# Two sides of a fused attention and channel-mix kernel: earlier release of one matmul group, and probability-times-value matmuls padded to 128 columns

### What does this kernel compute?

```python
# attention: Q and K from a Poincare-ball layer, V linear; 16 heads of 64
scores = einsum('bhqd,bhkd->bhqk', Qh, Kh) / sqrt(64)
out = einsum('bhqk,bhkd->bhqd', softmax(scores), Vh)
x = x + layernorm(out)
# channel mix, on y = layernorm(x)
y_prev = concatenate([zeros, y[:, :-1, :]], axis=1)
xr = mu_r * y + (1 - mu_r) * y_prev
xk = mu_k * y + (1 - mu_k) * y_prev
r = sigmoid(xr @ W_r.T)
out = r * (square(relu(xk @ W_k.T)) @ W_v.T)
x = x + layernorm(out)
```

### Which lines change?

It does two things. In `emit_bndD` the small fix-ups of the first token of each tile, which ran after both mixes, now run behind each mix, and the sigmoid branch's matmuls wait for the end of the first mix (`mix_r`) instead of the end of both. In the attention the probability matmuls take 128 stationary columns instead of 65 and write 128 PSUM partitions; the columns behind the 65 are whatever lies there (the next columns of V, or 64 columns of padding), and partitions 65 to 127 of the result are not read.

```diff
-    vsl = pool.alloc(2 * 16 * 130, BF16)
+    vsl = pool.alloc(2 * (16 * 130 + 64), BF16)
...
-            for dst, mu, mum1 in [(xr_fm, "mur", "murm1"),
-                                  (xk_fm, "muk", "mukm1")]:
+            for dst, mu, mum1, key in [(xr_fm, "mur", "murm1", "mix_r"),
+                                       (xk_fm, "muk", "mukm1", "mix")]:
...
-            for dst, mum1 in [(xr_fm, "murm1"), (xk_fm, "mukm1")]:
-                d4 = dst.rearrange("p (tt c i) -> p tt c i", tt=4, c=NCH)
                 b0 = d4[:, 0:1, :, 0:1].squeeze(3).squeeze(1)
...
                 tk_mix = V(lambda v, b3=b3: v.tensor_add(b3, dv24, b3),
                            inc=1)
+                cy[key] = tk_mix
...
-                        waits=[cy["mix"], tk_wset, pu[dc % 2]],
+                        waits=[cy["mix_r"], tk_wset, pu[dc % 2]],
...
-                vof = sl * 2080 + c * 130
+                vof = sl * 2144 + c * 130
                 T(lambda t, c=c, po=po, vof=vof: t.matmul(
-                    p_attA[0:65, :], vsl[:, vof:vof + 65],
+                    p_attA[:, :], vsl[:, vof:vof + 128],
                     PT[:, po:po + 512],
...
-                    p_attB[0:65, :], vsl[:, vof + 65:vof + 130],
+                    p_attB[:, :], vsl[:, vof + 65:vof + 193],
                     PT[:, po + 512:po + 1024],
```

More of the change, by code:

```diff
@@ L755, in build_nc @@
             "x2c": [None, None],
-            "mix": None, "v2": None, "ffn_pu": [None, None],
+            "mix": None, "mix_r": None, "v2": None,
+            "ffn_pu": [None, None],
             "of_free": None, "odma": [None, None], "rfree": None,
@@ L858, in emit_bndD @@
             x1n4 = x1n_fm.rearrange("p (tt c i) -> p tt c i", tt=4, c=NCH)
+            dv8 = dump.bitcast(F32)[:, 0:8]
+            dv24 = dump.bitcast(F32)[:, 8:32].rearrange(
+                "p (a b) -> p a b", a=3)
             tk_mix = None
-            for dst, mu, mum1 in [(xr_fm, "mur", "murm1"),
-                                  (xk_fm, "muk", "mukm1")]:
+            for dst, mu, mum1, key in [(xr_fm, "mur", "murm1", "mix_r"),
+                                       (xk_fm, "muk", "mukm1", "mix")]:
                 d4 = dst.rearrange("p (tt c i) -> p tt c i", tt=4, c=NCH)
@@ L875, in emit_bndD @@
                         ALU.mult, ALU.add), inc=1)
-            dv8 = dump.bitcast(F32)[:, 0:8]
-            dv24 = dump.bitcast(F32)[:, 8:32].rearrange(
-                "p (a b) -> p a b", a=3)
-            for dst, mum1 in [(xr_fm, "murm1"), (xk_fm, "mukm1")]:
-                d4 = dst.rearrange("p (tt c i) -> p tt c i", tt=4, c=NCH)
                 b0 = d4[:, 0:1, :, 0:1].squeeze(3).squeeze(1)
@@ L1026, in emit_loads @@
                 tk = Y(lambda y, pr=pr, sl=sl: y.dma_start(
-                    out=vsl[:, sl * 2080:(sl + 1) * 2080].rearrange(
+                    out=vsl[:, sl * 2144:sl * 2144 + 2080].rearrange(
                         "p (k x) -> p k x", k=16),
```

### What did one profiled run look like?

The page is one execution under the profiler, slowest core; times in us unless marked ns, Lnnn a source line. Parts: engine busy times, 40 slices in busy tenths (PEclk is TensorE's granted clock), DMA queues, the critical chain, the costliest instruction groups (busy, mean ns, idle before and its releaser), DMA issues.

```text
span 3345.8 us, 27915 instructions; the slowest of 8 cores (3334.9 to 3345.8 us)
## 1 busy us (share of the span) xinstructions
PE 1841.8 (55%) x7343; PEld 573.4 (17%) x7360; DVE 1453.6 (43%) x2455; ACT 1684.9 (50%) x1721; POOL 162.9 (5%) x256
## 2 busy tenths in 40 slices
PE   0363452377687687681506453426776867777504
PEld 0121120011121121120202121101111212212101
DVE  2255554211634626536425555540135364364363
ACT  0153655477657657651102643655776575674501
POOL 0001001000000000000000011010000000000000
PEclk9986676688898898896757776767888988989857
DMA  5512114422404314311062122063232142241211
GB/s 77 115 51 55 41 32 84 97 63 63 95 15 108 95 27 96 80 28 51 13 138 57 48 60 51 9 118 75 65 83 68 42 108 54 56 119 29 65 25 38
DMA packets 325786, 217.10 MB, mean 65 GB/s; under 512 B 276224, under 2 KB 284544, under 8 KB 325632
## 3 DMA queue, kind: packets, MB, share of 16 engines
q1 hardware_dynamic: 287488, 109.87, 15.2%
q0 software_dynamic: 38144, 105.45, 13.1%
HBM read 169.03 MB, written 42.21 MB: 63 GB/s over the span
## 4 chain that ended last, share of the span: by engine, by line
ACT 31%; DVE 26%; PE 24%; issue 7%; DMA 7%; SPq 3%; DVEq 1%; ACTq 1%; POOL 0%; POOLq 0%; another core or an unknown queue 0%
ACT pool L1102 17%; PE psc L946 3%; PE psc L682 3%; DVE pool L870 3%; PE psc L645 3%; PE psc L926 3%; PE p_attA L1046 3%; DVE dump L371 2%; DVE dump L368 2%; PE psc L1077 2%; PE p_attB L1054 2%; ACT pool L537 2%; ACT pool L540 2%; ACT pool L510 2%; DMA w_sb<-wvT 2%
## 5 line engine op out<-in xcount | busy, mean ns | idle before, releaser
L1102 ACT ACTIVATE pool<-psc 128x1024 bf16<-128x1024 f32 x1024 | 1048.9, 1024 | 526.1 <-PE psc L1084 449.7
L1046 PE MATMUL p_attA<-pool 128*65 128x512 bf16 x1024 | 433.0, 423 | 395.1 <-ACT pool L1102 199.0
L1077 PE MATMUL psc<-pool 64*128 64x512 bf16 x1024 | 421.3, 422 | 47.3 <-DMA pool<-s_vaug 47.3
L1054 PE MATMUL p_attB<-pool 128*65 128x512 bf16 x1024 | 431.1, 421 | 0.0
L1084 PE MATMUL psc<-pool 64*128 64x512 bf16 x1024 | 421.4, 422 | 0.0
L1107 DVE CAST pool<-p_attA 1x512 bf16<-1x512 f32 x64 | 43.8, 685 | 778.4 <-PE p_attB L1054 757.4
L682 PE MATMUL psc<-w_sb,pool 128*128 128x512 bf16 x500 | 137.5, 437 | 288.6 <-DVE pool L697 287.7
L905 PE MATMUL psc<-pool,w_sb 128*128 128x512 bf16 x512 | 132.7, 416 | 247.4 <-DVE smc L893 239.2
L1046 PEld LDWEIGHTS p_attA<-pool 128*65 128x65 bf16 x1024 | 114.9, 112 | 721.4 <-issue 721.4
L461 PE MATMUL psc<-dump,ones_bf 128*128 128x512 bf16 x59 | 30.7, 538 | 285.1 <-DVE dump L455 285.1
L1077 PEld LDWEIGHTS psc<-pool 64*128 64x128 bf16 x1024 | 91.4, 94 | 513.3 <-issue 513.3
(11 more groups left out here) (129 smaller groups left out, 2397.6 us busy)
## 6 DMA issues: line engine op xcount, KB each, us to landing
pool<-s_vaug SPq DMA_DIRECT2D x64, 520.0 KB, 5.5
pool<-s_kfm SPq DMA_DIRECT2D x64, 512.0 KB, 3.4
pool<-x POOLq DMA_DIRECT2D x8, 2048.0 KB, 9.7
pool<-x POOLq DMA_DIRECT2D x32, 512.0 KB, 4.1
out<-pool POOLq DMA_DIRECT2D x32, 512.0 KB, 3.0
s_vaug<-pool POOLq DMA_DIRECT2D x32, 260.0 KB, 2.5
s_qfm<-pool POOLq DMA_DIRECT2D x32, 256.0 KB, 4.7
s_kfm<-pool POOLq DMA_DIRECT2D x32, 256.0 KB, 4.6
```

The costliest lines, as they stand in the source:

```text
L1046: T(lambda t, c=c, po=po, vof=vof: t.matmul(p_attA[0:65, :], vsl[:, vof:vof + 65], PT[:, po:po + 512], start=(c == 0), stop=(c == 15), ski ...
L1054: tk = T(lambda t, c=c, po=po, vof=vof: t.matmul(p_attB[0:65, :], vsl[:, vof + 65:vof + 130], PT[:, po + 512:po + 1024], start=(c == 0), s ...
L1077: T(lambda t, kof=kof, qof=qof, reg=reg: t.matmul(psc[:, reg:reg + 512], Ksl[0:64, kof:kof + 128], Qsl[0:64, qof:qof + QB], start=True, st ...
L1102: lambda s, reg=reg, po=po: s.activation(PT[:, po:po + 1024], psc[:, reg:reg + 1024], AF.Exp, scale=0.125),
```

### What were the times without the change?

| | |
|---|---|
| time, median of 3 runs | 3343.28 us |
| the profiled execution's time | 3347.45 us |
| its span | 3345.8 us |
| TensorE matmul busy | 1841.8 us (55%) |
| ScalarE busy | 1684.9 us (50%) |
| VectorE busy | 1453.6 us (43%) |
| mean granted TensorE clock, this core | 0.807 |
| exponential, 1024 times | 1048.9 us, 1024 ns each |

### What did the forecast say?

The first sigmoid-branch matmul waits for all of VectorE's mixing (239.2 of 247.4 us of TensorE idle time there), and ScalarE paces attention at full clock. Gains of 31 + 24 + 5 + 10 = 70 us gave 3273 us, range 3222 to 3302.

### Did it help?

Change in run time: -2.1%.

The kernel with the change takes 3275.7 us (median of 9 runs) against 3345.11 us for the kernel before (median of 10 runs beside it). The ratio is 0.9794, with a 95% interval from 0.9775 to 0.9813: faster by 1.9 to 2.3%. In the two profiled executions the slowest core's span went from 3345.8 to 3271.5 us, 74.3 us less.

The account below looks back on a forecast made before the run.

Parts of the forecast that it names:

- Six inner blocks win all of their wait: Sigmoid-branch matmuls of the six inner blocks: held 5.1 us each, less than half the mixing, so all 31 us are won.
- Each tail wins one of the two mixes: After each sequence's last block: branch starts 11.9 us sooner, 24 us in all; second half of mixing hides behind the branch.
- Filling the inner gaps keeps TensorE's clock up: Waits ahead of the inner blocks' sigmoid branch: filling them may also keep the clock up, counted as 5 us.
- The padding: Attention probability matmuls: full columns might save two slow steps at 64 head pairs, 51 us; chance a quarter, counted 10 us.

### Why was the prediction right, and which of its terms were off?

The forecast was 3273 us, and the kernel took 3275.7 us. The main cause is the one named: TensorE no longer stands behind the whole mixing stage on VectorE. With the earlier release alone the kernel took 3282.1 us, 0.9784 of the time before; with the padding alone it took 3351.21 us, 0.9986, with an interval (0.9951 to 1.0021) that includes no change. Below, an inner block is one of the six whose channel mix runs between the head pairs of the next block, a tail one of the two that end a sequence, and the branch the 64 sigmoid-branch matmuls of a block.

- *Six inner blocks win all of their wait, 5.1 us each, 31 us.* Right. The wait was 5.3 us each: the prediction took both tails at 104.36 us, and the second stood at 102.99. The idle time of TensorE behind the mixing, 239.2 us in eight places, became 183.4 us in two. From the last attention matmul's start to the branch's start the six took 34.1 us in all before and 1.3 us after, 32.8 us less. The reason given also holds: the wait was shorter than half the mixing, 11.9 us, so waiting for the first half alone was enough.
- *Each tail wins one of the two mixes, 11.9 us, 24 us in all, and the second mix hides behind the branch.* Right, and nothing was given back. The wait after the first sequence's last block went from 104.36 to 92.44 us, 11.92 us less. The second mix ended 11.9 us into the sigmoid branch, which lasted 18.4 us there, so it was hidden.
- *Filling the inner gaps keeps TensorE's clock up, 5 us.* The mechanism was right and the term, for which the prediction gave no working, too small by half. In the wait of the block shown the granted clock fell to 0.50 (1.2 GHz) and stayed there for the first 3.4 us of the branch; with no wait it was 1.00 (2.4 GHz) from the first matmul. The stretch from the branch's first matmul to that of the next matmul group fell from 17.7 to 16.1 us, over six blocks from 107.1 to 96.8 us: 10 us. With 22 extra matmuls in the wait and the late start kept, the same 16.1 us came out and the kernel took 0.9962 of the time before, so it is the clock and not the earlier start. The size could have been estimated beforehand: 9 matmuls took those 3.42 us, and at the pace of the third matmul group at the full clock (64 in 13.97 us) they take 1.96, so about 1.5 us are lost in each of six blocks. The loss is not made up later, because ScalarE, which paces the rest of the branch, has to wait for the first eight.
- *The padding: full columns may make the clock rise two steps sooner at each of 64 head pairs, 51 us; a quarter of that, counted as 10 us.* That mechanism did not show itself, and the term was too large. After a change of head pair TensorE stands for 2.90 us with 65 and with 128 columns, and the granted clock is then 0.50. Two steps sooner would be 128 slow steps fewer; of a core's 960 steps 176 took over 1.3 us with the padding alone and 188 before (means of eight cores, 171 to 185 and 177 to 201). What the runs show is a slow step of 1.51 instead of 1.53 us, with the second of its probability matmuls 0.40 instead of 0.43 us behind the first. The weight load of these matmuls took 97 ns instead of 112; that it is the reason is likely, and not shown by a run of its own. The timed runs don't tell a small gain from none: the intervals with and without the padding on top of the release overlap (0.9775 to 0.9813 and 0.9745 to 0.9824). The profiled executions, one of each kernel, do: with the padding the attention steps of a core add up to 4 to 5 us less, and the cores' mean span is 2.9 us shorter without the release and 6.8 us shorter with it. So the padding wins some 3 to 7 us; 51 us is ruled out.

So 31 + 24 + 5 + 10 = 70 us came true as about 33 + 24 + 10 us from the release, 67 us, and some 3 to 7 us from the padding. The two small terms missed in opposite directions, by about 5 us and by 3 to 7 us, and that the sum came out better than its parts was luck.

The Trainium skill, "TensorE: Matmul & The Clock Gate", section "What's actually happening", describes a gate that lets through half of the array's clock pulses unless the engine has been busy. The trace agrees: 0.50 in the idle stretch, 1.00 where the stretch was filled. The same page, section "Weight-path perf modes — Fast Weight Load (FWL) and DoubleRow", says that the fast weight load is taken where all 128 columns of a weight that isn't FP32 are loaded. The trace agrees in direction, 97 ns at 128 columns against 112 ns at 65, but the matmuls that stream behind a load are unchanged.

### What carries over to other kernels?

Where an engine waits for the end of a stage of another, ask which part of the stage it needs first, order the stage by that, and release it there; the gain per place is the smaller of the wait and the part that no longer has to be awaited, so tails and inner blocks are counted apart. A wait of TensorE costs more than its idle time: here 5.5 us of idle cost another 1.6 us behind it, at half the clock, where ScalarE waited for the first result. Padding a matmul's stationary columns brought little here, where ScalarE sets the pace of most steps (3 to 7 us of 3340), and it didn't make the clock rise two steps sooner. An effect that small drowns in the time of the slowest core; the mean over all cores and the sum of the steps show it.

### What did the runs show of the hardware that was not expected?

The granted clock followed whether TensorE was at work, not what the work was worth: 22 matmuls of 128x512 whose result nobody reads kept it at 1.00 through a wait of 4.9 us in which it had fallen to 0.50 without them. The width of the stationary operand made no such difference: behind the same 2.90 us idle stretch the matmuls took 0.6 us each with 65 and with 128 columns. And loading more weights was faster, 97 ns for 128x128 against 112 ns for 128x65 on average, and at either clock: the median load of the first probability matmul fell from 108 to 96 ns at 2.4 GHz and from 131 to 105 ns at 1.2 GHz.
